# The one-hot matrices of a mixture-of-experts' lists, built choice by choice with a comparison against a scalar

## The edit

GpSimd waits once for all tile numbers, which are signalled before the gates are formed, and then compares the ramp with each tile number and multiplies by the token's number, for three of the four choices. VectorE does this for the fourth choice, and for all four choices it makes the row's one-hot and the tile's one-hot times the gate. So a block has nine VectorE instructions (four of 128 columns, five of 80) in place of two, three GpSimd instructions of 80 columns in place of one of 320, and none on ScalarE. `tile_hot` is gone.

```diff
-        tile_hot = hot.take(4, TOPK, TILES)
         weighed = hot.take(4, TOPK, 2, TILES)
...
+            pool.wait_ge(m5["tile"], 1)
             for t in range(NT):
-                pool.wait_ge(m5["tile"], t + 1)
                 if t >= 4:
                     pool.wait_ge(m5["hot"], t - 3)
-                nc.gpsimd.tensor_tensor(weighed[:, t % 4, :, 1, :], tile_hot[:, t % 4],
-                                        gate_at[:, t, :].unsqueeze(2).to_broadcast([P, TOPK, TILES]), ALU.mult).then_inc(m5["gat"], 1)
+                for k in range(TOPK - 1):
+                    ins = nc.gpsimd.tensor_scalar(weighed[:, t % 4, k, 0, :], const("ramp")[:, 0:TILES], tile_at[:, t, k:k + 1],
+                                                  token[:, t:t + 1], ALU.is_equal, ALU.mult)
+                ins.then_inc(m5["tok"], 1)
...
-            step(nc.vector.tensor_scalar(tile_at, zero_at, 1.0, None, ALU.add))
+            nc.vector.tensor_scalar(tile_at, zero_at, 1.0, None, ALU.add).then_inc(m5["tile"], 1)
+            v.wait_ge(m5["tile"], 1)
...
             for t in range(NT):
                 if t >= 4:
                     v.wait_ge(m5["hot"], t - 3)
-                nc.vector.tensor_tensor(tile_hot[:, t % 4], tile_at[:, t, :].unsqueeze(2).to_broadcast([P, TOPK, TILES]),
-                                        ramp[:, None, 0:TILES].to_broadcast([P, TOPK, TILES]), ALU.is_equal).then_inc(m5["tile"], 1)
-                nc.vector.tensor_tensor(row_hot[:, t % 4], row_at[:, t, :].unsqueeze(2).to_broadcast([P, TOPK, P]),
-                                        ramp[:, None, :].to_broadcast([P, TOPK, P]), ALU.is_equal).then_inc(m5["row"], 1)
+                for k in range(TOPK):
+                    nc.vector.tensor_scalar(row_hot[:, t % 4, k, :], ramp, row_at[:, t, k:k + 1], None, ALU.is_equal)
+                    ins = nc.vector.tensor_scalar(weighed[:, t % 4, k, 1, :], ramp[:, 0:TILES], tile_at[:, t, k:k + 1],
+                                                  gate_at[:, t, k:k + 1], ALU.is_equal, ALU.mult)
+                nc.vector.tensor_scalar(weighed[:, t % 4, TOPK - 1, 0, :], ramp[:, 0:TILES], tile_at[:, t, TOPK - 1:TOPK],
+                                        token[:, t:t + 1], ALU.is_equal, ALU.mult).then_inc(m5["gat"], 1)
...
-            for t in range(NT):
-                act.wait_ge(m5["tile"], t + 1)
-                if t >= 4:
-                    act.wait_ge(m5["hot"], t - 3)
-                nc.scalar.activation(weighed[:, t % 4, :, 0, :], tile_hot[:, t % 4], ACT.Copy, scale=token[:, t:t + 1]
-                                     ).then_inc(m5["tok"], 1)
...
             for t in range(NT):
-                pe.wait_ge(m5["row"], t + 1)
                 pe.wait_ge(m5["tok"], t + 1)
                 pe.wait_ge(m5["gat"], t + 1)
                 for k in range(TOPK):
```

More of the change, by code:

```diff
@@ L519, in two_layers @@
         y_rows = [nc.dram_tensor(f"y_rows{i}", (B * S + P, D), F32).ap() for i in range(2)]
-        m5 = {n: sem("m5_" + n) for n in ("hT_ps", "hT_sb", "lg_ps", "exp", "shift", "sel", "rank", "row", "tile", "tok", "gat", "hot",
+        m5 = {n: sem("m5_" + n) for n in ("hT_ps", "hT_sb", "lg_ps", "exp", "shift", "sel", "rank", "tile", "tok", "gat", "hot",
                                           "idx", "h_in", "y_in", "xT_ps", "xT", "u_ps", "s", "a", "aT_ps", "aT", "y_ps", "y",
```

## The program it belongs to

```python
logits = h @ wg
topv, topi = jax.lax.top_k(logits, TOP_K)          # TOP_K = 4, E = 16
gate = jax.nn.softmax(topv, -1)
weights = jnp.zeros_like(logits).at[bidx, sidx, topi].set(gate)
a = silu(einsum('bsd,edh->bseh', h, w1)) * einsum('bsd,edh->bseh', h, w3)
y = einsum('bseh,ehd->bsed', a, w2)
return x + einsum('bsed,bse->bsd', y, weights)
```

## Baseline

| what | value |
|---|---|
| time, median of three runs | 1914.95 us |
| time of the profiled execution | 1908.6 us |
| its span | 1906.8 us |
| TensorE (PE) busy | 1702.1 us, 89% |
| VectorE (DVE) busy | 1262.9 us, 66% |
| ScalarE (ACT) busy | 1080.3 us, 57% |
| GpSimd (POOL) busy | 1011.1 us, 53% |
| in 1588 to 1613 us, the loop that the change rewrites: DVE busy | 24.93 us of 25.00 |
| the same stretch: PE, POOL, ACT busy | 20.69, 17.63, 8.99 us |
| the same stretch: granted clock of TensorE, as a share of full speed | 0.89 |

### Profiler output for the unedited kernel

The page is one execution under the profiler, slowest core; times in us unless marked ns, Lnnn a source line. Parts: engine busy times, 40 slices in busy tenths (PEclk is TensorE's granted clock), DMA queues, the critical chain, the costliest instruction groups (busy, mean ns, idle before and its releaser), DMA issues.

```text
span 1906.8 us, 32717 instructions
## 1 busy us (share of the span) xinstructions
PE 1702.1 (89%) x10642; PEld 1198.9 (63%) x10642; DVE 1262.9 (66%) x3905; ACT 1080.3 (57%) x2876; POOL 1011.1 (53%) x1280
## 2 busy tenths in 40 slices
PE   6997999678888789999999999999999965999994
PEld 3665788433333367777777777777777754555552
DVE  5677444368889678877888788877787758122222
ACT  5443433346676657776777667776676731444441
POOL 7996000023220256656676666666666604688884
PEclk9999999669999899999999999999999977899997
DMA  5000000000010010000000000000000054355557
GB/s 168 1 2 1 17 1 1 0 1 1 2 45 1 17 56 18 10 18 18 18 9 18 18 18 10 17 18 18 17 11 9 1 203 156 69 83 82 83 83 174
DMA packets 80948, 71.16 MB, mean 37 GB/s; under 512 B 26384, under 2 KB 77712, under 8 KB 80784
## 3 DMA queue, kind: packets, MB, share of 16 engines
q1 hardware_dynamic: 65424, 48.09, 8.0%
q0 software_dynamic: 15360, 20.98, 7.1%
HBM read 49.92 MB, written 19.14 MB: 36 GB/s over the span
## 4 chain that ended last, share of the span: by engine, by line
PE 48%; DVE 23%; ACT 14%; issue 8%; POOL 5%; DMA 1%; SPq 0%; POOLq 0%; DVEq 0%; ACTq 0%
PE banks L1953 4%; PE banks L1965 4%; DVE wide_x L1172 4%; PE banks L1939 4%; PE banks L1974 3%; PE banks L2092 3%; PE banks L2182 3%; POOL wdT L815 2%; ACT wide_q L1549 2%; PE banks L1780 2%; DVE con L1201 2%; DVE wugT L1150 2%; POOL y_rows L829 2%; PE banks L2002 2%; PE banks L2019 2%
## 5 line engine op out<-in xcount | busy, mean ns | idle before, releaser
L1939 PE MATMUL banks<-wide_k,wide_q 128*128 128x512 f32 (+3 forms) x1024 | 288.2, 363 | 4.7 <-DVE con L1150 4.2
L747 POOL TENSOR_TENSOR wugT<-wugT,con 128x512 f32<-128x512 f32 (+1 forms) x256 | 233.4, 938 | 4.3 <-DVE con L1122 4.2
L1557 ACT ACTIVATE wugT<-wugT,con 128x512 f32<-128x512 f32 (+1 forms) x256 | 170.2, 666 | 109.3 <-DVE con L1150 108.5
L758 POOL TENSOR_TENSOR attn<-attn 128x320 f32<-128x320 f32 x128 | 112.5, 879 | 184.2 <-DVE attn L1110 184.2
L1150 DVE CUSTOM_DVE_ANT_0 wugT<-banks,wide_mask 128x512 f32<-128x512 f32 (+1 forms) x256 | 157.1, 614 | 62.3 <-PE banks L1939 60.5
L1939 PEld LDWEIGHTS banks<-wide_k,wide_q 128*128 128x128 f32 x1024 | 165.1, 189 | 47.4 <-issue 26.5
L1201 DVE TENSOR_REDUCE con<-banks 128x1 f32<-128x512 f32 x256 | 163.5, 680 | 36.2 <-PE banks L2032 36.1
L1965 PE MATMUL banks<-attn_turned,attn 128*64 128x256 f32 x1280 | 173.2, 392 | 0.0
L1383 DVE TENSOR_TENSOR late<-late,banks 128x256 f32<-128x256 f32 x80 | 33.7, 422 | 197.6 <-ACT late L1699 184.1
L1172 DVE TENSOR_TENSOR wide_x<-attn,wide_x 128x256 fp32r<-128x256 f32 (+1 forms) x256 | 144.8, 604 | 25.2 <-ACT wide_x L1589 25.2
L2182 PE MATMUL banks<-w,late 128*128 x320 | 158.0, 617 | 2.4 <-ACT late L1689 1.7
(11 more groups left out here) (311 smaller groups left out, 4332.6 us busy)
## 6 DMA issues: line engine op xcount, KB each, us to landing
w_stage<-in_L_ffn_wq_dram SPq DMA_DIRECT2D x32, 256.0 KB, 2.5
w<-in_L_ffn_w_dram SPq DMA_DIRECT2D x32, 256.0 KB, 5.5
late<-in_L_ffn_w_dram SPq DMA_DIRECT2D x16, 256.0 KB, 6.2
x<-in_L_attn_x_dram SPq DMA_DIRECT2D x4, 512.0 KB, 8.1
w_stage<-in_L_ffn_wk_dram SPq DMA_DIRECT2D x32, 64.0 KB, 2.4
w_stage<-in_L_ffn_wv_dram SPq DMA_DIRECT2D x32, 64.0 KB, 2.4
wo_sb<-in_L_ffn_wo_dram SPq DMA_DIRECT2D x1, 2048.0 KB, 8.4
y_rows<-x SPq DMA_DIRECT2D x1, 2048.0 KB, 7.6
```

The costliest lines, as they stand in the source:

```text
L747: nc.gpsimd.tensor_tensor(p, p, rinv[:, m:m + 1].to_broadcast([P, n]), ALU.mult).then_inc(at.sem["norm"], 1)
L1557: nc.scalar.activation(at.prob(m)[:, 0:n], at.prob(m)[:, 0:n], ACT.Exp, bias=negmax[:, m:m + 1], scale=-1.0, accum_out=rowsum[:, m:m + 1]) ...
L1939: ins = nc.tensor.matmul(sbank[:, 0:keys], wide_q[:, side, i, qcols], wide_k[side][:, w, 0:keys], start=(w == 0), stop=(w == 1))
```

## Measured

The kernel needs nearly the same time, 0.30% more.

The changed kernel takes 1915.93 us (median of 20 runs, 1911.28 to 1922.69) beside 1910.03 us for the kernel before in 20 runs (1903.87 to 1916.01). The ratio is 1.0030, with a 95% interval of 1.0019 to 1.0041: slower by 5.9 us in the medians, by 3.6 to 7.8 us in the interval. (The ratios in this document are those recorded with the runs; they can differ a little from the quotient of the medians beside them.) Single executions of either kernel spread by over 10 us, and the profiled one of the changed kernel, 1922.69 us with a span of 1920.9 us, was its slowest; so the stage is compared by stretches of its own and not by the spans.

The account below looks back on a forecast made before the run. VectorE was taken to bound the loop: 1.5 us of work plus 0.7 us waiting a block, 35 us against 23.94, is 11 us more; 0.5 us comes back behind it, giving 1925 us, range 1913 to 1935.

Parts of the forecast that it names:

- VectorE bounds the loop: One-hot loop before the change: VectorE sets its 23.94 us, 1.50 us for each of 16 blocks; TensorE needs 1.32 and follows.
- the lists behind it lie on the path: Behind the one-hot loop: until it ends no list of indices exists and no expert starts.
- VectorE and GpSimd held each other up in the kernel before: Loop before: the second tile comparison takes 1.01 us with GpSimd's multiplication running, read as the two engines excluding each other.
- doesn't escape GpSimd: Changed loop: VectorE's comparisons with a scalar still wait for GpSimd, some 0.7 us of its 0.9 us a block.
- VectorE's nine instructions: Changed loop: VectorE's comparisons of 128 and 80 columns cost 0.17 us each, 1.5 us a block.
- The 0.5 us of the 16-column instruction behind the loop: Behind the loop: the small TENSOR_SCALAR, 0.68 us beside GpSimd's instruction, gets back the 0.5 us it lost.
- the two terms: Changed loop: VectorE's own 1.5 us plus 0.7 us waiting for GpSimd, 2.2 us a block, 35 us in all.
- The rival: Changed loop: little exclusion, TensorE's 1.32 us a block bounds it, 21.1 us, time 1911.5 us; within 0.2% had chance 0.22.

## Afterwards

### Why the direction was right and the size was not

The main cause: VectorE now makes each block's one-hot rows with nine small instructions in place of two, and most of what they cost is paid per instruction. By the traces the loop that builds the matrices went from 23.94 to 32.96 us. With GpSimd's part taken out of the changed kernel, so that VectorE ran alone, the loop still took 31.06 us, 1.94 us a block. VectorE's two instructions before needed 1.01 us, about 16 us in all; with GpSimd's multiplication left out of the kernel before, the tile comparison indeed took 0.49 us. That is 15 us more of VectorE's own work, with 912 columns a block instead of 832. With the columns halved and VectorE alone a block still took 1.70 of the 1.94 us: on a straight line through the two, 0.52 ns a column, and 0.16 us an instruction that doesn't go with the columns. The page "VectorE: DVE Perf Modes" of the Trainium skill says in its section on the TRN2 errata that an operation reading SBUF pays a fixed extra latency for each instruction, and that many small tiles pay it once each. The 1.70 of 1.94 us that stayed with half of the columns agrees.

Point by point:

- That VectorE bounds the loop, and that the lists behind it lie on the path, was right. VectorE was busy 23.94 of 23.94 us before, its waiting for GpSimd included, and 32.96 of 32.96 after, and a pure delay of 8.79 us ahead of the loop of before raised the median from 1909.86 to 1917.81 us.
- That VectorE and GpSimd held each other up in the kernel before was right. Without GpSimd's multiplication the loop fell from 23.94 to 17.69 us and the time from 1910.65 to 1902.83 us. The page "SBUF — State Buffer" of the Trainium skill, section "SBUF: two separate sides", tells of a port pair that the two share as an exclusive lock, taken by a VectorE instruction with two SBUF inputs or in a two-port mode. The comparison's 1.00 us beside GpSimd and 0.49 without it agree.
- That a comparison with a scalar "doesn't escape GpSimd", so that VectorE waits for 0.7 of GpSimd's 0.9 us a block, 11 us in all, is the step that failed. I carried the price of a wait from a 320-column TENSOR_TENSOR of GpSimd to its 80-column TENSOR_SCALAR. GpSimd's three took longer than the 0.3 us each that I put, 0.72 us in the median and 0.63 at the shortest, but VectorE lost only 32.96 - 31.06 = 1.90 us, 0.12 us a block. The lock of that page, if these comparisons take it and hold it for the whole of a GpSimd instruction, would have cost more; here the measurement decides. In the list-making of these kernels a wait of the length of an instruction stood only where one of the two engines ran a TENSOR_TENSOR: VectorE's 16-column TENSOR_SCALAR took 0.68 us beside GpSimd's multiplication, and with the four row comparisons put back into one TENSOR_TENSOR, a GpSimd comparison that started under it took some 1.08 us instead of 0.70. Between two TENSOR_SCALARs it was 0.12 us a block. Why that is so wasn't tried.
- VectorE's nine instructions were put at 0.17 us each, 1.5 us a block or 24 us in all; alone they took 1.94 us a block, 31.06 us. The price came from 256-column rows with one number for each row, while five of the nine take two, and those need 0.23 us even at 80 columns. Together the two terms gave 35 us for the loop, against 32.96 and 32.72 in two traces: that it came so near is luck, as too little work and too much waiting partly cancelled.
- The 0.5 us of the 16-column instruction behind the loop came back: 0.68 to 0.16 us.
- The sum by the traces is VectorE's work +15.0, waiting for GpSimd from some 7.8 (23.94 less 16.2 of its own) down to 1.9, and 0.5 back behind the loop: about +8.5 us. The stretch from the loop's start to the first list of indices shows it, 28.32 to 36.82 us. Forecast was about +10 us, from 1914.95 to 1925 us with 1913 to 1935 as the range; measured were 5.9 us in the medians, 1910.03 to 1915.93, ratio 1.0030 (1.0019 to 1.0041). So some 2 us of the excess lie in the loop's two terms and the rest is open. The three runs at hand for the forecast lay high among the 20 that the kernel before had in the end, which moved the absolute time but not the change.
- What stays open is some 2.5 us between the 8.5 us of the traces and the 5.9 us of the medians. The stretches outside the list-making have the same instructions in both kernels, yet in eight traces of these variants the part behind the start of the lists took 287.4 to 290.6 us, and the loop (or the extra delay) began between 1588.26 and 1598.29 us. Such scatter can hide 2.5 us; no run tells whether it does.

The rival, that TensorE's 1.32 us would bound the loop, did not come about: in the changed kernel TensorE waited some 0.6 to 0.8 us for VectorE in most blocks. Its price was off too, since 1.32 us is a block's matmuls from start to end: with GpSimd's multiplication left out of the kernel before, TensorE ran without a gap and blocks followed each other in 1.08 us. GpSimd was not the limit either, but close: with the four row comparisons put back into one instruction, VectorE's block fell to 1.76 us, GpSimd's comparisons rose to 0.86 us each in the mean, and the stretch to the first list took 38.36 us, no better.

### What to carry to other kernels

Before a wide instruction is split so that each part can take a scalar, count instructions: here some 0.16 us for each was paid beside the cost of its columns, and nine of them cost more (15 us) than the contention that the change removed (5.9 us). Where an instruction shows twice its own time beside another engine (0.49 alone, 1.00 together), the neighbour's instruction is the place to look; leaving that work out gave 6.8 us, while rewriting both sides gave back less than it cost. A wait measured between one pair of operations is not a price for another pair: here it fell from 7.8 us to 1.9.

### What the runs showed of the hardware that was not expected

- An 80-column TENSOR_SCALAR with two numbers for each row took GpSimd 0.63 us before VectorE's comparisons began and 0.72 us in the median beside them, more than a 256-column one with one such number on the same engine elsewhere in the kernel (0.48 us in the median, 0.50 in the mean).
- On VectorE a TENSOR_SCALAR grew by 0.52 ns a column (1.94 to 1.70 us for 456 columns), while TENSOR_TENSOR grew by about 1 ns (0.41 to 0.60 us from 320 to 512 columns): the small comparisons were the faster form for each column and the dearer one in all.
- Next to VectorE's TENSOR_TENSOR of 512 columns it was GpSimd that stretched: a comparison that started under it took 0.90 to 1.31 us, and one beside TENSOR_SCALARs some 0.70, while VectorE's instruction stayed near its own time (0.71 us in the mean with GpSimd's comparisons, 0.68 beside its multiplication).
